# A perceiver block on one core: the residual half `xl` formed after, instead of before, the low half of the GELU output on VectorE

## The chip, the core and the metric

The kernel runs on one core of a Trainium2 chip. A core has engines that run side by side, each with an instruction queue of its own that it works through in order: TensorE (PE in the profile, its weight loads PEld), VectorE (DVE), ScalarE (ACT), GpSimd (POOL) and SyncE (SP). They meet only at semaphores. The metric is the device time of one execution in microseconds, median of the runs.

## The reference

The reference is one layer of a perceiver: 128 sequences of 32 tokens of width 128 attend to 257 context rows each, then to themselves, and then pass through four mixture layers. Only the last part is touched here. Cut to what matters, for 4096 tokens, four layers and four experts per layer:

```python
def _moe_layer(x, rw, rb, g, b, w1, b1, w2, b2):
    logits = einsum('bsh,he->bse', x, rw) + rb
    probs = softmax(logits); vals, idx = top_k(probs, 2)
    vals = vals / vals.sum(axis=-1, keepdims=True)
    xhat = (x - mean(x)) * rsqrt(var(x) + EPS)
    xe = xhat[None] * g[:, None, None, :] + b[:, None, None, :]
    h = gelu(einsum('ebsh,ehf->ebsf', xe, w1) + b1, approximate=False)
    y = einsum('ebsf,efh->ebsh', h, w2) + b2
    comb = einsum('bsk,bske->bse', vals, one_hot(idx, E))
    return einsum('bse,ebsh->bsh', comb, x[None] + y)
x = x + _L0_ffn_ref(_layernorm(x))     # four such layers in a row
```

Every expert is computed for every token, and the unchosen ones are weighted with zero.

## The kernel before, in words

The mixture part begins at about 640 us and lasts to the end. The tokens lie in 32 tiles of 128. A step (`run`, the class `Step`) takes one block of 4 tiles, so 512 tokens, through one layer: 8 blocks times 4 layers are 32 steps, numbered 0 to 31. A step has four units, one for each expert e = 0 to 3. The function `unit` is written once for each engine, and its order of statements is the order of the engine's queue. In the call `unit(u, v, f, third, e, final)`, `u` is the unit whose hidden layer is computed, `v` the unit before it, whose output is computed, `f` the next step, which is being prepared, and `third` the step after that.

Matmuls are in float16 with each operand split into a high and a low half. For a unit, TensorE's `hidden` (L1736) makes twelve matmuls of 512 columns into four banks, ScalarE puts GELU over them (`gf`, L1599) and rounds two banks at a time to `gh` (L1604). The low half `gl` is `gf - gh`: GpSimd forms it for the first two banks (L1586, 1024 columns), and VectorE for the last two in `low_half` (L1649, 1024 columns). TensorE's `outputs` of that unit (L1743, L1754) run one unit later, after the hidden matmuls of the next unit, and VectorE adds the result to the tokens in `combine` (L1663).

Between these, each step prepares the next. At e = 0 VectorE normalises (`xc`, L1637). At e = 1 TensorE transposes into `tbk` (L1766), ScalarE rounds to `xh` (L1609) and VectorE forms the low half `xl` (L1710). Also at e = 1 VectorE works out the deviations of the step after that (`deviations`, L1623 to L53; line L38 is the first small operation behind the statistics). At e = 2 TensorE multiplies with the router's weights (twelve matmuls of four columns, L1775). It waits for `xl` at that point, between the hidden matmuls of unit 2 and the outputs of unit 1:

```python
if f and e == 2:
    pe.wait_ge(d_xl, f.n + 1)
    wait(pe, d_r, RSTEPS * f.n)
```

The steps run through five pieces of code: step 0's preparation, one step that prepares step 1, a loop that prepares steps 2 to 7 (and on VectorE and ScalarE also splits the expert weights of later layers into halves, `low_weights` L1364, L1368), a loop that prepares steps 8 to 23, and one that prepares steps 24 to 29, followed by code without a loop for steps 30 and 31. Ahead of the loop for steps 8 to 23 TensorE waits once for the last split weights. In the preparation of step 31 no deviations are worked out any more.

Of the kernel before, what the change touches and what calls it, by code (L numbers as in the profile page):

```python
# [27 lines left out]
def wait(eng, sem, value):  # L28

    if not isinstance(value, int) or value > 0:  # L30
        eng.wait_ge(sem, value)
# [28 lines left out]
def inverse_deviation(dve, seed, rstd, work, tmp, var, done, base):  # L60

    newton(dve, rstd, work, tmp, done, emit_rstd(dve, seed, rstd, work, var, done, base))
    dve.wait_ge(done, base + RSTD_STEPS)


def build(nc, x, ctx, mask, Wq, bq, Wk, bk, Wv, bv, Wo, bo, W_qkv, b_qkv, W_out, b_out,
# [17 lines left out]
    with ExitStack() as whole:  # L84
# [1385 lines left out]
        with ExitStack() as S:  # L1470
# [98 lines left out]
            with nc.Block() as block:  # L1569
# [46 lines left out]
                def _(dve):  # L1616
                    def deviations(f):

                        base = LNS * f.n
                        mv, rs, rw = mv4[f.m2], rs4[f.m2], rw4[f.m2]  # L1620
                        dve.wait_ge(d_acc, 4 * E * f.n + 4 * E)
                        for k in range(4):
                            dve.bn_stats(st4[:, k, :], hs[:, f.tile(k), :].rearrange("p a c -> p (a c)")).then_inc(d_ln, 1)  # L1623
                        dve.wait_ge(d_ln, base + 4)
                        dve.memset(turn[:, :], 0.0)
                        for k in range(4):
                            dve.bn_aggr(mv[:, k, :], st4[:, k, :]).then_inc(d_ln, 1)
                        dve.wait_ge(d_ln, base + 8)
                        inverse_deviation(dve, seed, rs[:, :], rw[:, :], rt4[:, :], mv[:, :, 1], d_ln, base + 8)

                    def normalise(f, final):

                        mv, rs = mv4[f.m2], rs4[f.m2]
                        dve.wait_ge(d_ln, LNS * f.n + LNS)
                        wait(dve, d_xT, f.n)
                        for k in range(4):
                            dve.tensor_scalar(xc[:, k, :], hs[:, f.tile(k), :].rearrange("p a c -> p (a c)"),  # L1637
                                              mv[:, k, 0:1], rs[:, k:k + 1], ALU.subtract, ALU.mult).then_inc(d_x, 1)
                        if final:

                            blk = bass.ds(4 * f.block, 4)
                            dve.wait_ge(d_x, 4 * f.n + 4)
                            dve.tensor_tensor(hs[:, blk, :], hs[:, blk, :], xs[:, blk, :], ALU.add).then_inc(d_sum, 1)

                    def low_half(u):
                        h = FC // 2
                        dve.wait_ge(d_hi, 2 * u.n + 2)
                        wait(dve, d_y, u.n - 1)
                        dve.scalar_tensor_tensor(gl[u.m2][:, h:FC, :], gf[u.m2][:, h:FC, :], 1.0, gh[u.m2][:, h:FC, :],  # L1649
                                                 ALU.mult, ALU.subtract).then_inc(d_loD, 1)  # L1650

                    def combine(v, final):

                        dve.wait_ge(d_y, v.n + 1)
                        dve.wait_ge(d_acc, 4 * v.n + ACC0)
                        dve.wait_ge(d_comb, v.step.n + 1)
                        if final and v.e == 0:

                            due = v.step.n - LAST + 2
                            dve.wait_ge(d_sum, min(due, NBLK) if isinstance(due, int) else due)  # L1660
                        for k in range(4):
                            t = hs[:, v.step.tile(k), :].rearrange("p a c -> p (a c)")
                            dve.scalar_tensor_tensor(t, yb[v.m2][:, k * D:(k + 1) * D], comb[v.step.m2][:, k, v.e:v.e + 1],  # L1663
                                                     t, ALU.mult, ALU.add).then_inc(d_acc, 1)
# [36 lines left out]
                    def unit(u, v, f, third, e, final):  # L1701
                        if f and e == 0:
                            if not u:
                                deviations(f)
                            normalise(f, final)
                        if third and e == 1:
                            deviations(third)
                        if f and e == 1:
                            dve.wait_ge(d_xh, f.n + 1)
                            dve.tensor_tensor(xl[f.m2][:, :], tbk[:, :], xh[f.m2][:, :], ALU.subtract).then_inc(d_xl, 1)  # L1710
                        if u:
                            low_half(u)
                        if f and e == 2:
                            route(f)
                        if v:
                            combine(v, final)
                        if f and e == 3:

                            dve.tensor_scalar(sel2[:, :, :], sel[:, :, :], 0.5 / WS, None, ALU.mult).then_inc(d_comb2, 1)
                            dve.wait_ge(d_comb2, f.n + 1)  # L1720
                            dve.wait_ge(d_th, f.n + 1)
                            dve.scalar_tensor_tensor(comb[f.m2][:, :, :], th[:, :, :], 1.0, sel2[:, :, :],
                                                     ALU.add, ALU.mult).then_inc(d_comb, 1)
                    steps(dve, unit, low_weights, lead=True)

                @block.tensor
# [83 lines left out]
```

## Time and profile before

| what | value |
|---|---|
| time, median of 3 runs (lowest to highest) | 1398.18 us (1397.28 to 1399.78) |
| profiled execution's own time | 1399.78 us |
| its span in the trace | 1397.8 us |
| granted TensorE clock, mean over the span | 0.965 |
| PE busy | 1293.7 us, 93% |
| DVE busy | 1172.7 us, 84% |
| ACT busy | 1110.5 us, 79% |
| POOL busy | 713.4 us, 51% |

The profile is of the slowest of the three runs; its span is 2.0 us shorter than its time. All times in the trace are microseconds from the start of the span. A row of a timeline gives start, duration, engine, line of the source, operation, what it writes and reads, and in brackets how long the engine sat idle before it and what ended that. A "unit" of the mixture part takes about 5.5 to 6 us, a step about 23.

### The profile page before, as it was taken

How to read it: one execution, taken by the hardware profiler on the slowest of the kernel's cores; microseconds unless marked ns; L12 is line 12 of the kernel's file. 1: busy time of each engine (PE TensorE's matmuls, PEld its weight loads, DVE VectorE, ACT ScalarE, POOL GpSimd, SP SyncE). 2: the span in 40 equal slices, each digit the busy share in tenths (PEclk: the TensorE clock that was granted, in tenths of full speed). 3: DMA queues.
4: the chain of work that ended last, by engine and by line, in shares of the span. 5: the costliest groups of instructions: out<-in, count | busy, mean ns of one | idle time of the engine just before them, and what ended most of it. 6: DMA issues, size and time to landing. Idle time of an engine off the chain costs nothing.

```text
span 1397.8 us, 45708 instructions
## 1 busy us (share of the span) xinstructions
PE 1293.7 (93%) x15671; PEld 983.5 (70%) x15671; DVE 1172.7 (84%) x3413; ACT 1110.5 (79%) x1877; POOL 713.4 (51%) x557
## 2 busy tenths in 40 slices
PE   5898999999997699876999999999999999999998
PEld 3576778778775588853766767777777777777776
DVE  4699989999998679877999988788878887889885
ACT  3598999999996667536898978888888888888886
POOL 7176777777786745451444433333333333333333
PEclk9899999999998579988999999999999999999999
DMA  5885766767762288800000000000000000000000
GB/s 157 225 215 160 189 185 181 199 176 189 190 179 82 42 223 226 208 4 0 3 1 0 0 1 1 0 0 0 0 0 0 0 0 0 2 8 15 8 17 16
DMA packets 196207, 108.54 MB, mean 78 GB/s; under 512 B 89740, under 2 KB 194028, under 8 KB 196076
## 3 DMA queue, kind: packets, MB, share of 16 engines
q1 hardware_dynamic: 122032, 84.65, 21.7%
q10 hardware_dynamic: 74044, 22.17, 7.3%
q8 instruction: 79, 1.29, 0.4%
q14 instruction: 52, 0.43, 0.1%
HBM read 67.62 MB, written 39.03 MB: 76 GB/s over the span
## 4 chain that ended last, share of the span: by engine, by line
PE 46%; DVE 3%; issue 2%; ACT 1%; DVEq 0%; ACTq 0%
PE pair L1754 22%; PE pair L1736 20%; PE pair L1743 2%; PE pair L1775 1%; PE pair L1766 1%; DVE hs L1663 1%; ACT gf L1599 0%; DVE w1p L1364 0%; DVE gl L1649 0%; DVE w2p L1368 0%; DVE rw L38 0%; DVE st L1623 0%; DVE xl L1710 0%; ACT gh L1604 0%; DVE rs L53 0%
## 5 line engine op out<-in xcount | busy, mean ns | idle before, releaser
L1586 POOL TENSOR_TENSOR gl<-gf,gh 128x1024 f16<-128x1024 f32 x128 | 287.2, 2243 | 480.5 <-ACT gh L1604 480.5
L1599 ACT ACTIVATE gf<-pair,b1c 128x512 f32<-128x512 f32 x512 | 326.8, 679 | 97.1 <-PE pair L1736 87.2
L1754 PE MATMUL pair<-w2p,gh 128*128 (+1 forms) x4096 | 357.2, 219 | 0.0
L1754 PE MATMUL pair<-w2p,gl 128*128 (+1 forms) x2048 | 349.6, 219 | 0.0
L1754 PEld LDWEIGHTS pair<-w2p,gh 128*128 128x128 f16 x4096 | 319.8, 98 | 22.7
L404 POOL TENSOR_TENSOR pl<-p,ph 128x1024 f16<-128x1024 f32 x128 | 272.7, 2131 | 119.2 <-ACT ph L461 119.1
L1736 PE MATMUL pair<-xh,w1p 128*128 128x512 f16 x1024 | 327.2, 381 | 2.5 <-DVE w2p L1368 1.7
L1604 ACT ACTIVATE gh<-gf 128x1024 f16<-128x1024 f32 x256 | 270.6, 1057 | 25.4 <-ACT gf L1599 2.4
L1649 DVE SCALAR_TENSOR_TENSOR gl<-gf,gh 128x1024 f16<-128x1024 f32 x128 | 161.6, 1262 | 81.4 <-ACT gh L1604 79.1
L1754 PEld LDWEIGHTS pair<-w2p,gl 128*128 128x128 f16 x2048 | 200.3, 98 | 0.0
L1736 PE MATMUL pair<-xl,w1p 128*128 128x512 f16 x512 | 194.8, 380 | 0.0
L1736 PEld LDWEIGHTS pair<-xh,w1p 128*128 (+1 forms) x1024 | 100.5, 98 | 110.6 <-issue 3.8
L460 ACT ACTIVATE p<-pair 128x512 f32<-128x512 f32 x256 | 158.0, 617 | 23.9 <-PE pair L866 21.8
L461 ACT ACTIVATE ph<-pair 128x512 f16<-128x512 f32 x256 | 160.5, 627 | 0.0
L768 DVE TENSOR_REDUCE mx<-pair 128x4 f32<-128x1024 f32 x128 | 154.0, 1203 | 2.0 <-PE pair L839 0.9
L1663 DVE SCALAR_TENSOR_TENSOR hs<-pair,comb,hs 128x128 f32 (+1 forms) x512 | 143.4, 342 | 1.0 <-PE pair L1754 0.7
L889 PE MATMUL pair<-VX,ph 128*128 128x36 f16 x1024 | 92.3, 180 | 8.7 <-DVE sl L629 5.9
L889 PEld LDWEIGHTS pair<-VX,ph 128*128 128x128 f16 x1024 | 83.8, 97 | 20.4 <-issue 14.6
L890 PE MATMUL pair<-VX,ph 128*128 128x36 f16 x1024 | 91.7, 179 | 0.0
L891 PE MATMUL pair<-VX,pl 128*128 128x36 f16 x1024 | 91.7, 179 | 0.0
L819 PE MATMUL pair<-cT,WkT 128*128 128x512 f32 x128 | 73.0, 652 | 19.7 <-ACT cT L451 12.3
L866 PE MATMUL pair<-QS,KS 98*128 98x128 f16 x1024 | 83.5, 225 | 4.0 <-ACT ph L461 3.1
(237 smaller groups left out, 2462.0 us busy)
## 6 DMA issues: line engine op xcount, KB each, us to landing
KS<-k_parts_dram SPq DMA_DIRECT2D x64, 384.0 KB, 4.5
k_parts_dram<-kh SPq DMA_DIRECT2D x64, 256.0 KB, 2.7
cx<-in_ctx_dram ACTq DMA_DIRECT2D x30, 512.0 KB, 4.6
k_parts_dram<-kl SPq DMA_DIRECT2D x64, 128.0 KB, 3.1
w1p<-in_L_ffn_w_dram SPq DMA_DIRECT2D x8, 512.0 KB, 5.5
w2p<-in_L_ffn_w_dram SPq DMA_DIRECT2D x8, 512.0 KB, 7.4
QS<-q_parts_dram ACTq DMA_DIRECT2D x128, 24.0 KB
Q<-q_parts_dram SPq DMA_DIRECT2D x32, 96.0 KB
```

The lines of the kernel that those rows point to most:

```text
L404: pool.tensor_tensor(pl[n % 4][:, :, :], p32[n % 2][:, :, :], ph[n % 4][:, :, :], ALU.subtract).then_inc(pl_done, 1)
L460: act.activation(p32[n % 2][:, c, :], TB[:, c * 512:(c + 1) * 512], ACT.Exp)
L461: act.activation(ph[n % 4][:, c, :], TB[:, c * 512:(c + 1) * 512], ACT.Exp).then_inc(t_read[c], 1)
L768: dve.tensor_reduce(mx[n // PB % 2][:, :, n % PB], RB[:, :].rearrange("p (g k) -> p g k", g=G), AX.X, ALU.max, negate=True).then_inc(r_rea ...
L889: pe.matmul(o, p_hi, hi, start=(c == 0), stop=False)
L1586: pool.tensor_tensor(gl[u.m2][:, 0:h, :], gf[u.m2][:, 0:h, :], gh[u.m2][:, 0:h, :], ALU.subtract).then_inc(d_loP, 1)
L1599: act.activation(gf[u.m2][:, c, :], hb[c][:, :], ACT.Gelu, scale=1.0 / WS, bias=b1c[:, u.step.expert(u.e), c]).then_inc(d_g, 1)
L1604: act.activation(gh[u.m2][:, c - 1:c + 1, :], gf[u.m2][:, c - 1:c + 1, :], ACT.Copy).then_inc(d_hi, 1)
L1649: dve.scalar_tensor_tensor(gl[u.m2][:, h:FC, :], gf[u.m2][:, h:FC, :], 1.0, gh[u.m2][:, h:FC, :], ALU.mult, ALU.subtract).then_inc(d_loD, 1)
L1663: dve.scalar_tensor_tensor(t, yb[v.m2][:, k * D:(k + 1) * D], comb[v.step.m2][:, k, v.e:v.e + 1], t, ALU.mult, ALU.add).then_inc(d_acc, 1)
L1736: last = pe.matmul(hb[c][:, :], w1p[:, u.step.expert(u.e), part, c * P:(c + 1) * P].rearrange("p a f -> p (a f)"), x[k][u.step.m2][:, :], ...
L1754: last = pe.matmul(yb[v.m2][:, t * D:(t + 1) * D], g[:, c, t * P:(t + 1) * P], w2p[:, le, part, c, :].rearrange("p a h -> p (a h)"), start ...
```

## The change

On VectorE, in the second unit of each step (e = 1), the call `low_half(u)` stands before the two statements that form `xl`, where it stood behind them. No instruction is added, removed or resized, on any engine.

```diff
@@ -1705,11 +1705,11 @@
                             normalise(f, final)
                         if third and e == 1:
                             deviations(third)
+                        if u:
+                            low_half(u)
                         if f and e == 1:
                             dve.wait_ge(d_xh, f.n + 1)
                             dve.tensor_tensor(xl[f.m2][:, :], tbk[:, :], xh[f.m2][:, :], ALU.subtract).then_inc(d_xl, 1)
-                        if u:
-                            low_half(u)
                         if f and e == 2:
                             route(f)
                         if v:
```

VectorE's queue in the loop for steps 8 to 23, at the place where `deviations` ends (its last operation is L53). A sign - is the kernel before, + the changed one; brackets name the semaphores waited for:

```order
 L53 SCALAR_TENSOR_TENSOR rs_0<-rt_0,rs_0 128x4 [waits d_ln]
 L63 REGISTER_ALU
-L1710 TENSOR_TENSOR xl<-pair,xh 128x512 [waits d_xh,d_ln]
-L1647 ISA
-L1649 SCALAR_TENSOR_TENSOR gl<-gf,gh 128x1024 [waits d_y,d_hi]
+L1647 ISA [waits d_ln]
+L1649 SCALAR_TENSOR_TENSOR gl<-gf,gh 128x1024 [waits d_y,d_hi]
+L1712 TENSOR_TENSOR xl<-pair,xh 128x512 [waits d_xh]
 L1655 ISA [waits d_y]
 L1663 SCALAR_TENSOR_TENSOR hs<-pair,comb,hs 128x128 [waits d_comb,d_acc]
```

The operation of 512 columns has moved behind that of 1024 columns, its line number is now 1712, and the register instruction of L1647 stands ahead of both. The pair as a whole keeps its place between the deviations and `combine`.

VectorE's queue in the preparation of step 31, where no deviations stand ahead:

```order
 L1663 SCALAR_TENSOR_TENSOR hs<-pair,comb,hs 128x128 [waits d_comb,d_acc,d_y]
 L1663 SCALAR_TENSOR_TENSOR hs<-pair,comb,hs 128x128 x3
-L1710 TENSOR_TENSOR xl<-pair,xh 128x512 [waits d_xh]
-L1649 SCALAR_TENSOR_TENSOR gl<-gf,gh 128x1024 [waits d_y,d_hi]
+L1649 SCALAR_TENSOR_TENSOR gl<-gf,gh 128x1024 [waits d_y,d_hi]
+L1712 TENSOR_TENSOR xl<-pair,xh 128x512 [waits d_xh]
 L1663 SCALAR_TENSOR_TENSOR hs<-pair,comb,hs 128x128 [waits d_comb,d_sum,d_acc,d_y]
 L1663 SCALAR_TENSOR_TENSOR hs<-pair,comb,hs 128x128 x3
```

The same exchange, directly behind the `combine` of the unit before.

TensorE's queue, which the change leaves as it is, in the loop for steps 8 to 23, where the router's matmuls follow the hidden ones:

```order
L1736 MATMUL pair<-xl,w1p 128x512
L1736 ISA
L1736 MATMUL pair<-xh,w1p 128x512
L1770 REGISTER_ALU
L31 REGISTER_ALU [waits d_xl]
L1775 ISA [waits d_r]
L1775 MATMUL pair<-rwp,xh 128x4
```

The wait for `xl` stands there with nothing behind it let through: the router's matmuls and then the outputs are queued after it.

## Rows read from the trace of the kernel before

**Rows 1.** The page: busy time of each engine, and the chain that ended last, by line.

```profile
PE 1293.7 (93%) x15671; PEld 983.5 (70%) x15671; DVE 1172.7 (84%) x3413; ACT 1110.5 (79%) x1877; POOL 713.4 (51%) x557
...
PE pair L1754 22%; PE pair L1736 20%; PE pair L1743 2%; PE pair L1775 1%; PE pair L1766 1%; DVE hs L1663 1%; ACT gf L1599 0%; DVE w1p L1364 0%; DVE gl L1649 0%; DVE w2p L1368 0%; DVE rw L38 0%; DVE st L1623 0%; DVE xl L1710 0%; ACT gh L1604 0%; DVE rs L53 0%
```

**Rows 2.** Busy time by stretch: PE, PEld, DVE, ACT, POOL, clock, DMA share, GB/s.

```profile
663.00:806.00 143.00, 137.57 (x1573) 99.45 (x1574) 136.12 (x396) 125.96 (x181) 61.45 (x25) 1.00 0.00 1
...
831.00:1178.00 347.00, 344.53 (x3893) 248.91 (x3892) 280.37 (x931) 283.01 (x390) 129.85 (x60) 1.00 0.00 0
1178.00:1338.00 160.00, 159.93 (x1832) 115.95 (x1832) 140.03 (x442) 132.70 (x183) 61.11 (x28) 1.00 0.03 9
```

**Rows 3.** One line's instructions, L1710: count, duration in ns (min/median/max), first and last start.

```profile
L1710 DVE TENSOR_TENSOR xl<-pair,xh x32: 691/691/692, 646.1 to 1357.9; 128x512 f16<-128x512 f32 x32
```

**Rows 4.** Timeline of PE: first router matmul of steps 1, 7, 8, 23, 24, 30, 31.

```profile
663.35 0.20 PE L1775 MATMUL pair<-rwp,xh 128*128 128x4 f16 x2 [1.64 <-DVE xl L1710]
...
805.55 0.20 PE L1775 MATMUL pair<-rwp,xh 128*128 128x4 f16 x2 [0.85 <-DVE xl L1710]
...
830.45 0.17 PE L1775 MATMUL pair<-rwp,xh 128*128 x1 [0.17 <-issue]
...
1177.79 0.18 PE L1775 MATMUL pair<-rwp,xh 128*128 x1 [0.16 <-issue]
...
1200.82 0.20 PE L1775 MATMUL pair<-rwp,xh 128*128 128x4 f16 x2
...
1337.57 0.20 PE L1775 MATMUL pair<-rwp,xh 128*128 128x4 f16 x2
...
1360.26 0.19 PE L1775 MATMUL pair<-rwp,xh 128*128 128x4 f16 x2
```

**Rows 5.** Timeline of DVE around `xl` of step 16.

```profile
1011.16 1.30 DVE L38 SCALAR_TENSOR_TENSOR rw<-mv 128x4 f32<-128x4 f32 x1
...
1014.66 0.69 DVE L1710 TENSOR_TENSOR xl<-pair,xh 128x512 f16<-128x512 f32 x1
1015.27 1.21 DVE L1649 SCALAR_TENSOR_TENSOR gl<-gf,gh 128x1024 f16<-128x1024 f32 x1
1016.40 1.12 DVE L1663 SCALAR_TENSOR_TENSOR hs<-pair,comb,hs 128x128 f32 x4
```

**Rows 6.** Timelines of POOL, ACT and PE in the same stretch.

```profile
1010.31 2.13 POOL L1586 TENSOR_TENSOR gl<-gf,gh 128x1024 f16<-128x1024 f32 x1 [3.14 <-ACT gh L1604]
...
1011.48 1.06 ACT L1604 ACTIVATE gh<-gf 128x1024 f16<-128x1024 f32 x1
...
1015.63 0.18 PE L1775 MATMUL pair<-rwp,xh 128*128 x1 [0.16 <-issue]
```

**Rows 7.** Timelines of four engines, from the router of step 4 to `xl` of step 5.

```profile
734.26 3.19 POOL L1586 TENSOR_TENSOR gl<-gf,gh 128x1024 f16<-128x1024 f32 x1 [2.85 <-ACT gh L1604]
...
734.45 0.20 PE L1775 MATMUL pair<-rwp,xh 128*128 128x4 f16 x2 [0.85 <-DVE xl L1710]
...
736.51 2.01 DVE L1649 SCALAR_TENSOR_TENSOR gl<-gf,gh 128x1024 f16<-128x1024 f32 x1
...
747.78 1.06 ACT L1604 ACTIVATE gh<-gf 128x1024 f16<-128x1024 f32 x1
...
749.60 1.22 DVE L1649 SCALAR_TENSOR_TENSOR gl<-gf,gh 128x1024 f16<-128x1024 f32 x1
...
752.35 2.76 POOL L1586 TENSOR_TENSOR gl<-gf,gh 128x1024 f16<-128x1024 f32 x1 [3.52 <-ACT gh L1604]
...
754.35 0.78 DVE L38 SCALAR_TENSOR_TENSOR rw<-mv 128x4 f32<-128x4 f32 x1
```

**Rows 8.** Timeline of PE where it waits for the last split weights.

```profile
816.11 0.39 PE L1736 MATMUL pair<-xh,w1p 128*128 128x512 f16 x1 [1.70 <-DVE w2p L1368]
```

**Rows 9.** Timeline of DVE: `xl` of step 24 and of step 31.

```profile
1199.99 0.69 DVE L1710 TENSOR_TENSOR xl<-pair,xh 128x512 f16<-128x512 f32 x1
...
1357.90 0.69 DVE L1710 TENSOR_TENSOR xl<-pair,xh 128x512 f16<-128x512 f32 x1 [2.30 <-ACT xh L1609]
```

## The prediction, made before the changed kernel ran

> **What bounds the kernel now.** I read the page first. TensorE is busy 93% of the span, and the chain that ended last runs nearly all through its lines L1754 and L1736 in the mixture part [rows 1]. Both say: look there for idle time of PE, and for what ends it. The change touches VectorE alone, so the question is whether PE ever waits for one of the two operations that trade places.
>
> The busy time by stretch splits the mixture part into stages with different limits [rows 2]. From 831 to 1338 us PE is busy over 99% of the time and VectorE 81 to 88%: PE sets the pace. From 663 to 806 us VectorE is busy for 136.12 of 143 us, so nearly full, and PE for 137.57.
>
> The view of line L1710 gives 32 operations `xl` of 0.69 us [rows 3]. Their one reader is the router's matmul on PE. The timeline of PE gives when the router starts in each step, and so the length of a step [rows 4]: steps 2 to 7 take (805.55 - 663.35)/6 = 23.70 us each, step 8 takes 24.90, steps 9 to 23 take (1177.79 - 830.45)/15 = 23.16, step 24 takes 23.03, steps 25 to 30 take (1337.57 - 1200.82)/6 = 22.79, and step 31 takes 22.69. In steps 1 to 7 the router's row names `xl` as what PE waited for (1.64 us once, 0.85 us in each later one of that stage).
>
> In steps 8 to 23 the profile writes "issue" with 0.16 or 0.17 us. I do not read that as "xl is not waited for". In step 16 `xl` ends at 1014.66 + 0.69 = 1015.35 and the router starts at 1015.63, 0.28 later [rows 5, 6]. In step 24 `xl` ends at 1200.68 and the router starts at 1200.82, 0.14 later [rows 4, 9]. The queue of steps 8 to 23 has a register instruction between the wait and the first router matmul, which fills the other 0.14. So `xl` is the last thing to come in both stages, or has at most 0.15 us to spare. Step 31 is the exception: with no deviations ahead of it, `xl` ends at 1358.59 and the router starts at 1360.26, 1.67 us later [rows 4, 9].
>
> **The change part by part.** Nothing is added or removed; two operations trade places, 31 times (step 0's `xl` has no `low_half` beside it).
>
> *The step's price.* In step 16 the two start 0.61 us apart, and `combine` starts 1.13 us after `gl` [rows 5]. Placed first, `gl` starts where `xl` started, at 1014.66, and `xl` 1.13 later, at 1015.79. Nothing else holds `gl` there: its input `gh` was ready at 1011.48 + 1.06 = 1012.54 [rows 6], 2.1 us before. `xl` then ends at 1016.48, the router starts at 1016.76, and `combine` still starts at 1016.40. What waits behind is PE's whole queue: the router, the outputs of unit 1, the hidden matmuls of unit 3. The register instruction ahead of `gl`, which `xl` used to cover, is no row of the trace; I put it at 0 to 0.1 us and take 0. If `xl` has 0.15 us to spare in steps 8 to 23, the price there is 0.98. So 0.98 to 1.23, taken as 1.13.
>
> *Does it add up from step to step?* It does if the next `xl` hangs on PE and not on a clock of VectorE's own. L38, the first small operation of the deviations, starts at 1011.16 and takes 1.30 us, though it has four columns; it ends at 1012.46, and POOL's `gl` of 2.13 us ends at 1012.44 [rows 5, 6]. VectorE is held there until GpSimd is done, and GpSimd started when `gh` came, which came from PE's hidden matmuls. From L38 on VectorE has no gap up to `xl`. So `xl` stands at a fixed distance behind PE's own work of the same step: when PE is 1.13 us late, so is the next `xl`, and the next wait comes on top. Nothing is made up.
>
> The Trainium skill, "SBUF — State Buffer", section "Who interferes with whom", says that a VectorE instruction with two SBUF inputs and a GpSimd instruction that reads SBUF lock each other out for the whole instruction, and one with a single SBUF input does not. `gl` has two such inputs, `xl` has one and reads the other from PSUM. The trace agrees at `gl`: POOL's took 3.19 us instead of 2.13 beside VectorE's, and VectorE's 2.01 instead of 1.21 beside POOL's [rows 5 to 7]. By that rule `gl` moved forward lets GpSimd go 0.6 us sooner in steps 2 to 7; what that would be worth stands as a rival below.
>
> *Steps 9 to 23 and 24 to 30:* 15 and 7 step lengths, each 1.13 longer: 16.95 + 7.91 = 24.9 us.
>
> *Step 1:* PE already waits 1.64 us for `xl`, which comes 1.13 later: +1.1.
>
> *Steps 2 to 7* have a cover. VectorE is full there and the step length of 23.70 is its own work, which does not grow. PE works 23.70 - 0.85 = 22.85 us of it. Two chains go from a router through PE back to the next one [rows 7]. Through POOL: router 734.45 to POOL's `gl` at 752.35 is 17.90; its 2.13 (unhindered, as in rows 6; the 2.76 holds a wait for VectorE) and 0.02 bring the end of L38; from L38's end, 755.13, to the router at 734.45 + 23.70 = 758.15 are 3.02. With 1.13 added: 24.20. Through ScalarE: `gh` ends at 748.84, so `gl` may start at about 748.87, 14.42 after the router; from `gl` at 749.60 to the router at 758.15 are 8.55; with 1.13: 24.10. The longer one replaces the 23.70: 6 x 0.50 = 3.0 us. The bounds are 0 (VectorE's work stays the longest) and 6 x 1.13 = 6.8.
>
> *Step 8:* PE waits 1.70 us for the last split weights, until 816.11 [rows 8]. They come from VectorE, which is not later against its own `xl`, while the router now starts 1.13 later; so 1.13 of that wait is spent already, and the delay at the next `xl` takes its place. Net 0; it may be -1.7 to +0.8 by how POOL and VectorE meet (1.70 if the wait goes altogether, 0.8 if VectorE is held once as its `gl` in rows 7 was).
>
> *Step 31:* `gl`'s input is ready ahead of `xh` in ScalarE's queue, so `gl` starts by 1357.90 at the latest, `xl` ends by 1357.90 + 1.13 + 0.69 = 1359.72 and releases the router by 1359.86, before 1360.26. Cost 0.
>
> *Sum:* 1.1 + 3.0 + 0 + 24.9 + 0 = 29.0 us on the profiled execution of 1399.78: 1428.8. That execution was 1.6 above the median, so for a median 1398.2 + 29.0 = **1427.2 us**.
>
> **Rivals.**
>
> *The first stage hides it.* VectorE is full in steps 2 to 7, and that speaks for it; the two chains of 24.1 and 24.2 speak against it. Then steps 2 to 7 cost nothing, and the weights' wait of 1.70 in step 8 may go too: 1398.2 + 1.1 + 24.9 - 1.7 = 1422.5.
>
> *The first stage pays in full.* If PE's wait of 0.85 stays whole and 1.13 comes on top, as where PE sets the pace: 1398.2 + 1.1 + 6.8 + 24.9 = 1431.0. Against it: VectorE reaches the `gl` of rows 7 0.73 us after it could have.
>
> *The clock falls.* PE's waits grow to 2.77 us in step 1 and to about 1.3 in each later one. Granted clock is 1.00 (2.4 GHz) through waits of 0.85 in every step and of 1.70 once [rows 2, 4, 8], which speaks against it. If an eighth of each step (22.69/8 = 2.8 us) ran at 1.2 GHz, it would take 2.8 us more, 31 times: about 1514. The Trainium skill, "TensorE: Matmul & The Clock Gate", section "HAM oscillation — how this bites in real kernels", describes such drops in kernels whose matmul bursts are parted by waits.
>
> *Faster, by the port.* GpSimd's `gl` of unit 2 asks for its turn while VectorE's `gl` of unit 1 holds it, and ends late (3.19 for 2.13); it then holds VectorE's next `gl` (2.01 for 1.21) [rows 7]. With `gl` 0.6 us sooner, both end sooner, and VectorE's full step shrinks by about 0.55, six times: 1398.2 - 3.3 = 1394.9. It decides only if the router does not wait for `xl`, so if `xl` had over 1.1 us to spare. It has that in step 31 alone.
>
> *Nothing happens.* `xl` would have to be off the path although 7 routers name it.
>
> **How the numbers follow.** The forecast gets 0.79, the hiding first stage 0.10, the full first stage 0.05, the clock 0.02, faster 0.03, nothing 0.01. The price of 0.98 to 1.23 over 23 steps moves the forecast by -3.5 to +2.3, steps 2 to 8 by -4.8 to +4.5, rarely together; the range 1421.5 to 1432.5 takes in the first two rivals. 0.2% of 1398.2 is 2.8 us, which is about what these runs can tell from no change; by that bound faster 0.03, same 0.01, slower 0.96.
>
> **What would show it.** Step lengths by the router's first matmul: about 24.3 in steps 9 to 23, 23.9 in 25 to 30, 24.2 in 2 to 7, 22.7 in step 31. PE's idle time before the router about 1.3 us in steps 9 to 23, and put down to `xl`, and about 1.4 in steps 2 to 7. L38 ending with POOL's `gl` as before. The router still 0.28 us behind `xl`'s end in steps 8 to 23. POOL's `gl` beside the moved one shorter than 3.19. I am wrong on the mechanism if the step grows by under 0.9 or over 1.3 us in steps 9 to 23, or if L38 no longer ends with POOL's; and wrong on the sum if steps 2 to 7 stay at 23.7 or go to 24.8.

## The result, and the profile after

The changed kernel takes 1441.34 us (median of 4 runs, 1437.91 to 1443.34), the kernel before 1398.01 on the same chip (4 runs, 1397.28 to 1399.78). The ratio is 1.0305, with a 95% interval of 1.0281 to 1.0331. The sign was forecast; the size was not: 43.3 us more, where 29.0 was forecast, and the range ended at 1432.5. The profiled execution of the changed kernel took 1440.04 us, 40.3 more than the one of before.

The page of the changed kernel, to be read beside [rows 1]:

```profile
PE 1298.9 (90%) x15671; PEld 988.7 (69%) x15671; DVE 1156.3 (80%) x3413; ACT 1109.5 (77%) x1877; POOL 704.6 (49%) x557
...
PE 21%; DVE 17%; issue 10%; ACT 5%; DVEq 2%; ACTq 0%
PE pair L1754 11%; PE pair L1736 9%; DVE hs L1663 3%; ACT gf L1599 3%; DVE rw L38 2%; ACT gh L1604 2%; DVE st L1623 2%; DVE xl L1712 1%; DVE xc L1637 1%; DVE rs L53 1%; DVE rt L49 1%; DVE rt L51 1%; PE pair L1775 1%; PE pair L1743 1%; DVE gl L1649 1%
```

The same instructions run in a longer span. In the chain that ended last, L1754 and L1736 of PE had 42% of the span before and have 20% now; the deviations (L38, L49, L51, L53), `hs`, `gf` and `xl` have entered it. The chain no longer stays on PE: in each step it leaves PE and comes back by way of VectorE.

The timeline of PE, to be read beside [rows 4], with the first router matmul of steps 1, 7, 8, 23, 24, 30 and 31:

```profile
663.52 0.22 PE L1775 MATMUL pair<-rwp,xh 128*128 128x4 f16 x2 [2.79 <-DVE xl L1712]
...
817.73 0.20 PE L1775 MATMUL pair<-rwp,xh 128*128 128x4 f16 x2 [1.53 <-DVE xl L1712]
...
842.06 0.18 PE L1775 MATMUL pair<-rwp,xh 128*128 x1 [1.48 <-DVE xl L1712]
...
1209.23 0.17 PE L1775 MATMUL pair<-rwp,xh 128*128 x1 [1.48 <-DVE xl L1712]
1233.57 0.18 PE L1775 MATMUL pair<-rwp,xh 128*128 128x4 f16 x1 [1.34 <-DVE xl L1712]
...
1378.00 0.20 PE L1775 MATMUL pair<-rwp,xh 128*128 128x4 f16 x2 [0.96 <-DVE xl L1712]
...
1400.69 0.17 PE L1775 MATMUL pair<-rwp,xh 128*128 128x4 f16 x1
```

The waits that read 0.17 "issue" before are now 1.48 us, and the profile names `xl`. The differences of these starts are the lengths of the steps:

| steps | before | forecast | after | after - before, all steps of the row |
|---|---|---|---|---|
| 1 | 16.48 | +1.1 | 17.63 | +1.15 |
| 2 to 7, mean | 23.70 | 24.20 | 25.70 | +12.0 |
| 8 | 24.90 | 24.90 | 24.33 | -0.6 |
| 9 to 23, mean | 23.16 | 24.29 | 24.48 | +19.8 |
| 24 to 30, mean | 22.83 | 23.96 | 24.11 | +9.0 |
| 31 | 22.69 | 22.69 | 22.69 | 0 |

The sum is 41.4; the first router stood 1.0 us earlier than in the profile of before, which leaves the 40.3. Of the 12.4 us by which the mixture part is off the 29.0, steps 2 to 7 hold 9.0, steps 9 to 30 hold 3.9, and step 8 takes 0.6 off.

The stretches of the changed kernel show one of the reasons in the column after POOL, the granted clock. First steps 2 to 7 one by one, then steps 9 to 23, then a part of step 5:

```profile
663.50:689.60 26.10, 24.27 (x260) 17.75 (x260) 20.36 (x65) 19.87 (x28) 9.05 (x5) 0.94 0.01 2
689.60:715.70 26.10, 24.52 (x262) 18.17 (x263) 19.69 (x67) 20.87 (x30) 8.69 (x5) 0.93 0.01 2
715.70:740.70 25.00, 22.83 (x261) 16.50 (x262) 22.86 (x67) 21.53 (x32) 9.99 (x5) 1.00 0.00 1
740.70:766.70 26.00, 24.46 (x261) 18.11 (x261) 19.78 (x67) 20.47 (x30) 8.61 (x5) 0.93 0.00 0
766.70:791.70 25.00, 22.85 (x260) 16.49 (x260) 22.90 (x67) 21.54 (x32) 10.00 (x5) 1.00 0.00 0
791.70:817.70 26.00, 24.48 (x260) 18.12 (x260) 19.78 (x67) 20.47 (x30) 8.59 (x5) 0.93 0.00 0
842.10:1209.20 367.10, 344.88 (x3900) 249.12 (x3900) 279.48 (x931) 283.39 (x391) 127.97 (x61) 1.00 0.00 0
741.90:745.30 3.40, 3.40 (x36) 3.40 (x34) 3.09 (x13) 0.63 (x2) 0.04 (x1) 0.50 0.00 0
```

In four of the six steps the mean clock is 0.93 or 0.94, because it stands at 0.50 (1.2 GHz) for 3.4 us, as in the last row. These four steps take 26.0 to 26.1 us and PE is busy 24.3 to 24.5 of them; the two at full clock take 25.0, and PE is busy 22.8 with the same matmuls. So a fall costs PE 1.6 us. The steps themselves differ by only 1.0, because the two at full clock have 0.54 us of another kind in them, which the part on why the prediction was wrong takes up. In all of [rows 2] the clock was 1.00.

The second reason is in the timeline of VectorE and its neighbours in step 16 (start, duration, idle time before it in brackets):

```profile
1031.20 2.13 POOL L1586 TENSOR_TENSOR gl<-gf,gh 128x1024 f16<-128x1024 f32 x1 [3.14 <-ACT gh L1604]
1032.06 1.29 DVE L38 SCALAR_TENSOR_TENSOR rw<-mv 128x4 f32<-128x4 f32 x1
...
1035.36 0.16 DVE L53 SCALAR_TENSOR_TENSOR rs<-rt,rs 128x4 f32<-128x4 f32 x1
1035.74 1.23 DVE L1649 SCALAR_TENSOR_TENSOR gl<-gf,gh 128x1024 f16<-128x1024 f32 x1 [0.22 <-DVE rs L53]
1036.88 0.69 DVE L1712 TENSOR_TENSOR xl<-pair,xh 128x512 f16<-128x512 f32 x1
1037.48 1.12 DVE L1663 SCALAR_TENSOR_TENSOR hs<-pair,comb,hs 128x128 f32 x4
1037.85 0.18 PE L1775 MATMUL pair<-rwp,xh 128*128 x1 [1.48 <-DVE xl L1712]
```

`xl` starts 1.14 us behind `gl`, ends at 1037.57, and the router starts 0.28 later, all as worked out from [rows 5, 6]. New is the 0.22 us of idle time ahead of `gl`: from the start of the last L53 to `gl` it is 0.38, while the small operations stand 0.20 apart. L38 still ends (1033.35) with POOL's `gl` (1033.33).

### The profile page after: what moved, and what is told of

The parts are those of the page before. It is cut to its first block, busy times and chain, and to the rows that moved or that the text cites. A ratio compares the mean times of both kernels' runs of the same rounds, so it can differ in the third digit from the quotient of the medians.

```text
span 1438.2 us, 45679 instructions
## 1 busy us (share of the span) xinstructions
PE 1298.9 (90%) x15671; PEld 988.7 (69%) x15671; DVE 1156.3 (80%) x3413; ACT 1109.5 (77%) x1877; POOL 704.6 (49%) x557
## 3 DMA queue, kind: packets, MB, share of 16 engines
q8 instruction: 80, 1.31, 0.4%
## 4 chain that ended last, share of the span: by engine, by line
PE 21%; DVE 17%; issue 10%; ACT 5%; DVEq 2%; ACTq 0%
PE pair L1754 11%; PE pair L1736 9%; DVE hs L1663 3%; ACT gf L1599 3%; DVE rw L38 2%; ACT gh L1604 2%; DVE st L1623 2%; DVE xl L1712 1%; DVE xc L1637 1%; DVE rs L53 1%; DVE rt L49 1%; DVE rt L51 1%; PE pair L1775 1%; PE pair L1743 1%; DVE gl L1649 1%
## 5 line engine op out<-in xcount | busy, mean ns | idle before, releaser
L1586 POOL TENSOR_TENSOR gl<-gf,gh 128x1024 f16<-128x1024 f32 x128 | 278.4, 2175 | 530.6 <-ACT gh L1604 530.6
L1754 PE MATMUL pair<-w2p,gh 128*128 (+1 forms) x4096 | 363.3, 221 | 0.0
L1754 PE MATMUL pair<-w2p,gl 128*128 (+1 forms) x2048 | 355.3, 221 | 0.0
L1754 PEld LDWEIGHTS pair<-w2p,gh 128*128 128x128 f16 x4096 | 323.9, 99 | 22.9 <-issue 0.3
L1736 PE MATMUL pair<-xh,w1p 128*128 128x512 f16 x1024 | 326.8, 380 | 1.2 <-ACT gf L1599 1.2
L1649 DVE SCALAR_TENSOR_TENSOR gl<-gf,gh 128x1024 f16<-128x1024 f32 x128 | 158.0, 1234 | 140.5 <-ACT gh L1604 132.2
L1754 PEld LDWEIGHTS pair<-w2p,gl 128*128 128x128 f16 x2048 | 202.5, 99 | 0.0
L1736 PE MATMUL pair<-xl,w1p 128*128 128x512 f16 x512 | 194.8, 380 | 0.0
L1736 PEld LDWEIGHTS pair<-xh,w1p 128*128 (+1 forms) x1024 | 100.5, 98 | 109.0 <-ACT gf L1599 2.7
```

What stands on the lines that cost most here:

```text
L1586: pool.tensor_tensor(gl[u.m2][:, 0:h, :], gf[u.m2][:, 0:h, :], gh[u.m2][:, 0:h, :], ALU.subtract).then_inc(d_loP, 1)
L1736: last = pe.matmul(hb[c][:, :], w1p[:, u.step.expert(u.e), part, c * P:(c + 1) * P].rearrange("p a f -> p (a f)"), x[k][u.step.m2][:, :], ...
L1754: last = pe.matmul(yb[v.m2][:, t * D:(t + 1) * D], g[:, c, t * P:(t + 1) * P], w2p[:, le, part, c, :].rearrange("p a h -> p (a h)"), start ...
```

## The experiments

"The mixture part" below is the time from the first router matmul of step 0 to that of step 31 in the profiled execution: 713.4 us before, 754.8 after. It leaves out what comes ahead of it, whose length differs between profiled executions by up to 5 us (step 0's router stands at 642.8 to 648.0).

### The trade in steps 2 to 7 alone, and in all others

On the kernel before, a flag picks the place (the second kernel has `not` in front of the flag):

```diff
+swapped = unit_flags["splits"]
+if u and swapped:
+    low_half(u)
 if f and e == 1:
     ... xl ...
-if u:
+if u and not swapped:
     low_half(u)
```

> The two operations trade places only in the preparation of steps 2 to 7 (where expert weights are split); all others are as before. Theory (lock chain plus register instruction plus clock): steps 2 to 7 grow by about 12 us as in the full change, of which about 7 us are four stretches at a granted clock of 0.5 and about 5 us the longer chain through PE; step 8 loses 0.6 to 1.7 us of its wait for weights; total 1398 + 11 = about 1409, mean clock of 663 to 818 us below 0.98. Rival (only the chain I priced at 0.50 a step): 1398 + 3 = 1401, clock 1.00. Rival (cost is spread evenly over all 30 steps): 1398 + 43 x 6/30 = 1407, without a clock drop.

> The two operations trade places everywhere except in steps 2 to 7. Theory: steps 9 to 23 take 24.48 us, 25 to 30 24.1, clock 1.00 there; 1 + 22 x 1.32 = 30 us over the kernel before: about 1428. The rival that steps influence each other across stages would give another step length than 24.48 in steps 9 to 23.

Steps 2 to 7 alone: 1407.81 against 1399.13, ratio 1.0063 (1.0038 to 1.0087). All others: 1431.27, ratio 1.0223 (1.0196 to 1.0251). The mixture parts are 8.9 and 30.8 us longer. Steps of both kernels, the first line of the first kernel, the others of the second:

```profile
661.30:812.80 151.50, 140.38 (x1561) 102.19 (x1562) 131.97 (x396) 125.96 (x180) 58.02 (x25) 0.98 0.00 1
```

```profile
665.50:807.40 141.90, 137.12 (x1561) 98.99 (x1562) 131.75 (x394) 124.03 (x177) 58.72 (x25) 1.00 0.00 1
833.60:1200.60 367.00, 344.77 (x3900) 249.22 (x3900) 279.72 (x931) 283.23 (x391) 128.08 (x61) 1.00 0.00 0
```

Where `low_half` is not moved, steps 2 to 7 keep their 142 us at full clock. Where only these are moved, they take 151.5 and the clock falls again, in two of these steps and in step 8, here after router waits of 2.17, 1.65 and 1.65 us (the last one is the fall in step 8), and not after ones of 2.18, 1.91, 1.64 and 1.54. The trade in the other steps costs by itself what it costs in the whole change: 367.0 against 367.1 in steps 9 to 23. So the two stages are two prices, and the first stage does not hide anything. They meet in step 8 alone, which is 0.25 us shorter in the first kernel, 1.3 longer in the second and 0.6 shorter in the whole change.

### PE kept busy ahead of its wait

On the changed kernel, six matmuls without a use stand ahead of the wait for `xl` in steps 2 to 7. To make room for them, the wait for `xl` comes behind the wait for `d_r`, and that in all steps:

```diff
-pe.wait_ge(d_xl, f.n + 1)
 ... wait for d_r ...
+if unit_flags["splits"]:
+    for _ in range(6):
+        pe.matmul(lbk[:, :], ident16[:, :], pick[:, 0:4, :]..., start=True, stop=True)
+pe.wait_ge(d_xl, f.n + 1)
```

> The changed kernel with six extra matmuls of 512 columns on TensorE, into a bank that the router then overwrites, put in front of the wait for xl in steps 2 to 7 only; they take about 1.3 us of a wait of 1.5 to 2.2 us, so they cost no time of their own. Theory (PE's idle time lets the clock fall to 1.2 GHz in four stretches of that stage): the clock stays 1.00 from 663 to 818 us, the four stretches at half speed go, and the time falls by about 7 us, from 1441 to about 1434. Rival (the extra time of that stage comes from how GpSimd and VectorE hold each other up): no change, 1441. If the fillers themselves delay the router: 1441 to 1444.

1432.87 against 1399.13, ratio 1.0233 (1.0209 to 1.0257). The mixture part is 4.8 us shorter than after the change: 750.0 for 754.8. Steps 3 to 7 give 4.9 of it, 123.2 us for 128.1. First these steps (with 2.6 us of step 8), then step 2, whose wait of 2.86 us at its start comes ahead of the first filled one:

```profile
687.20:813.00 125.80, 123.31 (x1380) 87.85 (x1381) 115.29 (x336) 107.36 (x154) 49.23 (x21) 1.00 0.00 1
661.00:687.20 26.20, 25.77 (x266) 18.60 (x266) 20.17 (x65) 19.77 (x28) 8.87 (x5) 0.93 0.01 3
```

More work on PE, and less time: the clock stays at 1.00 in steps 3 to 7, which held three of the four falls.

The two waits in their new order have an effect of their own, which the steps without added matmuls show. In step 16:

```profile
1030.56 0.68 DVE L1715 TENSOR_TENSOR xl<-pair,xh 128x512 f16<-128x512 f32 x1
...
1031.43 0.33 PE L1782 MATMUL pair<-rwp,xh 128*128 x2 [1.39 <-DVE xl L1715]
```

The router starts 0.19 us behind the end of `xl` where it was 0.28, and steps 9 to 23 take 24.39 us for 24.48; in steps 2 to 7 the distance is 0.06 for 0.13. That gives 1.6 us in steps 9 to 30, while step 8 takes 1.4 back. Of the 4.9 us of steps 3 to 7 about 0.4 are the new order too, so three falls are 4.5 to 4.9 us: 1.5 to 1.6 us each. The steps are now 24.43 and 24.96 us by turns.

### The wait that the register instruction carries

The deviations end with a wait of VectorE for its own result. It used to be followed by `xl`; the register instruction of `low_half` came behind `xl`, beside its 0.69 us. Now the register instruction follows the wait and carries it, and `gl` comes behind both. This kernel drops the wait, on the changed kernel:

```diff
-inverse_deviation(dve, seed, rs[:, :], rw[:, :], rt4[:, :], mv[:, :, 1], d_ln, base + 8)
+newton(dve, rs[:, :], rw[:, :], rt4[:, :], d_ln,
+       emit_rstd(dve, seed, rs[:, :], rw[:, :], mv[:, :, 1], d_ln, base + 8))
```

> The changed kernel without the wait of VectorE for the end of its own last deviation step, which the next user waits for anyway. Theory (in the loops the register instruction of L1647 stands behind that wait and so costs 0.18 us per step uncovered): gl starts 0.20 us after the start of the last small operation instead of 0.38, steps 9 to 23 take 24.30 instead of 24.48, total 1441 - 28 x 0.18 = about 1436. Rival (the 0.18 is the register instruction itself, wait or none): no change, 1441.

1432.64 against 1399.13, ratio 1.0242 (1.0219 to 1.0264). The timeline of VectorE in step 16:

```profile
1028.51 0.16 DVE L53 SCALAR_TENSOR_TENSOR rs<-rt,rs 128x4 f32<-128x4 f32 x1
1028.71 1.23 DVE L1650 SCALAR_TENSOR_TENSOR gl<-gf,gh 128x1024 f16<-128x1024 f32 x1
1029.85 0.68 DVE L1713 TENSOR_TENSOR xl<-pair,xh 128x512 f16<-128x512 f32 x1
```

`gl` starts 0.20 us behind L53 where it was 0.38, and steps 9 to 23 take 24.30 us for 24.48. The difference of 0.18 is the whole gap. The straight-line step 30 of the changed kernel shows it from the other side: there the register instruction is absent, the wait is still there, and `gl` comes 0.19 us behind L53:

```profile
1375.93 0.16 DVE L53 SCALAR_TENSOR_TENSOR rs<-rt,rs 128x4 f32<-128x4 f32 x1
1376.12 1.22 DVE L1649 SCALAR_TENSOR_TENSOR gl<-gf,gh 128x1024 f16<-128x1024 f32 x1
```

That step is 23.81 us against 22.69 before: 1.12, the forecast's price without the gap. So neither the wait alone nor `gl` costs the 0.18, but the wait on a register instruction, which nothing covers now. The mixture part is 6.4 us shorter than after the change: 3.8 of it in steps 9 to 30 is the gap. Steps 2 to 7 are 4.0 us shorter, with the gap gone and two falls of the clock in place of four (after waits of 1.67 and 1.99, and not after ones of 2.66 and 1.99), and step 8 takes 1.6 back. Without the gap, steps 9 to 23 cost 1.14 us each over the kernel before and steps 24 to 30 7.9 us together: the forecast's 1.13 and 7.91.

### Both taken away

Both edits together, on the changed kernel.

> The changed kernel with both: six filler matmuls ahead of the wait in steps 2 to 7, and without VectorE's wait for its last deviation step. Theory: the two causes are independent, steps 2 to 7 take about 24.7 us (24.25 to 24.8), steps 9 to 23 take 24.3 or less, no stretch at half clock after 670 us; total about 1427 to 1430, against 1441 for the full change and near the 1427 that the chain alone gives. Rival (another cause beside these two in steps 2 to 7): over 25 us a step there.

1427.79 against 1398.56, ratio 1.0207 (1.0182 to 1.0232), the mixture part 29.8 us longer than before the change. Steps 2 to 7, at full clock throughout:

```profile
661.50:808.60 147.10, 144.90 (x1597) 102.44 (x1597) 133.41 (x395) 124.70 (x178) 56.85 (x25) 1.00 0.00 1
```

Without the two things that the forecast had at nothing, the total comes to its 1427.2 and close to its 29.0. Part of that is luck, as the parts show: +1.1 in step 1, +4.9 in steps 2 to 7 (forecast 3.0), +0.8 in step 8 (0), +15.6 in steps 9 to 23 (16.95), +7.4 in steps 24 to 30 (7.9). Steps 9 to 30 are low because of the waits in their new order, 0.10 us a step against the kernel without the last wait (24.20 for 24.30). With 0.10 in these 22 steps and 0.07 in steps 2 to 7 put back, I estimate 32 to 33 us for the two causes taken away alone, so 3 to 4 more than forecast, nearly all of it in steps 2 to 8.

Step 2 takes 24.42 us here, after a router wait of 2.73, and no fall follows; the same step with a fall took 26.24 in the kernel with filled waits alone. Of these 1.8 us the gap is 0.18, which leaves 1.6 for the fall.

### Longer waits elsewhere

Do waits make the clock fall, or is it something of steps 2 to 7? On the changed kernel, `xl` is computed twice in all other steps:

```diff
 if f and e == 1:
     dve.wait_ge(d_xh, f.n + 1)
+    if not unit_flags["splits"]:
+        dve.tensor_tensor(xl[f.m2][:, :], tbk[:, :], xh[f.m2][:, :], ALU.subtract).then_inc(d_twice, 1)
+        dve.wait_ge(d_twice, ...)
     dve.tensor_tensor(xl[f.m2][:, :], tbk[:, :], xh[f.m2][:, :], ALU.subtract).then_inc(d_xl, 1)
```

> The changed kernel with xl computed twice in every step but 2 to 7, which makes PE wait about 0.8 us longer there, some 2.3 us instead of 1.48. Theory (PE's waits of about 2 us and more let the clock fall in some steps, those of 1.5 do not): stretches at a granted clock of 0.50 appear between 840 and 1400 us, and the time grows by more than the 24 x 0.8 = 19 us of the second xl. Rival (the stage from 663 to 818 us loses its clock for another reason than the length of the wait): clock stays 1.00 from 840 us on, 1441 + 19 = 1460.

1482.94 against 1398.56, ratio 1.0589 (1.0562 to 1.0615). The router now waits 2.20 to 2.22 us in steps 9 to 23. Two of these steps:

```profile
898.70:925.40 26.70, 24.54 (x260) 18.02 (x260) 18.52 (x64) 18.67 (x27) 8.42 (x5) 0.94 0.00 0
925.50:950.60 25.10, 22.95 (x260) 16.57 (x260) 19.93 (x64) 18.88 (x27) 8.48 (x5) 1.00 0.00 1
```

11 of the 15 steps are of the first kind (26.8 us) and 4 of the second (25.2), again 1.6 us apart, though each has the same wait. At 1.48 us none of the 15 steps had a fall. So the falls follow PE's waits and not the stage, and a wait 0.72 us longer brings them where there were none. The length of a wait does not decide it alone: the longest one of a step that kept its clock is 3.65 us, in the third kernel of "`xl` moved forward" below. Which of the steps with such a wait gets a fall, the runs do not settle.

### The lock between GpSimd and VectorE

The forecast has the delay add up because L38 is held until GpSimd's `gl` ends. Two kernels try that. The first, on the kernel before, replaces L38 and its neighbours by forms in which the first reads one SBUF operand:

```diff
-inverse_deviation(dve, seed, rs[:, :], rw[:, :], rt4[:, :], mv[:, :, 1], d_ln, base + 8)
+dve.tensor_scalar(rw[:, :], mv[:, :, 1], EPS, None, ALU.add).then_inc(d_ln, 1)
+dve.wait_ge(d_ln, base + 9)
+... the two integer operations of the first guess, as before ...
+newton(dve, rs[:, :], rw[:, :], rt4[:, :], d_ln, base + 11)
```

> The kernel before, with L38's operation of two SBUF inputs written as one with a single input (add of a constant to the same numbers). Theory (GpSimd holds the first small operation with two SBUF inputs): in steps 8 to 23 the rewritten one takes about 0.16 us instead of 1.30 to 1.67, and the next, which has two inputs, is held instead and again ends with GpSimd's gl; step length unchanged at 23.16, total 1398. Rival (the first operation behind the statistics waits for VectorE's own pipeline): the rewritten one takes over 1 us as well.

1400.17 us in one run, against 1399.79. The expectation missed: the operation with one input took as long as the one with two. That is what its rival said, by which the first operation behind the statistics waits for VectorE's own pipeline. POOL's `gl` and VectorE's row in step 16:

```profile
1010.93 2.14 POOL L1586 TENSOR_TENSOR gl<-gf,gh 128x1024 f16<-128x1024 f32 x1 [3.13 <-ACT gh L1604]
...
1011.79 1.30 DVE L1629 TENSOR_SCALAR rw<-mv 128x4 f32<-128x4 f32 x1
1013.13 0.16 DVE L1631 TENSOR_TENSOR rs<-rw,seed 128x4 int32<-128x4 int32 x1
```

It ends at 1013.09 and POOL's at 1013.07. The Trainium skill, "SBUF — State Buffer", section "Who interferes with whom", counts `tensor_scalar` among the operations that can take the port pair shared with GpSimd, also with one input; the forecast's short form of that section leaves this out. By that rule the lock can still act in this kernel, and the trace agrees as far as it goes, as both operations end within 0.02 us. As a test between lock and rival the kernel decides nothing: the end of both at one time speaks for the lock, the length of 1.30 fits either, and the step lengths (23.15) could not move.

The second kernel, on the changed one, halves GpSimd's operation: it leaves out the low half of the second bank of its columns, and PE reads the first bank twice.

```diff
-pool.tensor_tensor(gl[u.m2][:, 0:h, :], gf[u.m2][:, 0:h, :], gh[u.m2][:, 0:h, :],
+pool.tensor_tensor(gl[u.m2][:, 0:1, :], gf[u.m2][:, 0:1, :], gh[u.m2][:, 0:1, :],
```

> The changed kernel with GpSimd's gl cut from 1024 columns to 512 (the second bank's low half is left out, and TensorE multiplies the first bank's in its place, so matmuls and their number are the same). Theory (the next xl hangs on GpSimd's gl, which holds VectorE at L38): GpSimd's operation takes about 1.07 us instead of 2.13, L38 ends about 1.06 us sooner, PE's wait in steps 9 to 23 falls from 1.48 to about 0.4 and the step from 24.48 to about 23.4; total about 1441 - 22 x 1.06 - a few us in steps 2 to 7 = 1410 to 1418. Rival (L38 waits for something of VectorE's own): L38 keeps its 1.3 to 1.7 us, the step its 24.48.

1409.59 us in one run, against 1401.44 in one run of the kernel before. POOL and VectorE in one step, and then all of L38 from 842 to 1209 us (count, busy us, mean ns, idle us before):

```profile
1015.36 1.16 POOL L1586 TENSOR_TENSOR gl<-gf,gh 128x512 f16<-128x512 f32 x1 [4.11 <-ACT gh L1604]
1015.86 0.68 DVE L38 SCALAR_TENSOR_TENSOR rw<-mv 128x4 f32<-128x4 f32 x1
```

```profile
L38 DVE SCALAR_TENSOR_TENSOR rw<-mv 128x4 f32<-128x4 f32 x16 | 10.7, 669 | 0.5
```

In the changed kernel the same view has L38 at

```profile
L38 DVE SCALAR_TENSOR_TENSOR rw<-mv 128x4 f32<-128x4 f32 x15 | 22.4, 1490 | 0.5
```

GpSimd's operation is 0.97 us shorter (2.13 to 1.16), steps 9 to 23 are 0.97 shorter (24.48 to 23.51), and PE's wait falls from 1.48 to 0.51. L38 is the same operation behind the same statistics and takes half as long, which the rival of VectorE's own pipeline does not allow. (The opening says that the engines meet only at semaphores; GpSimd and VectorE also meet in such holds.) An operation on an engine that is busy half of the span is on the path in full. This is the chain: router, hidden matmuls, `gh`, GpSimd's `gl`, L38, the small operations, `gl`, `xl`, router.

### `xl` moved forward

If steps 8 to 23 wait for `xl` even before the change, an earlier `xl` must win there. On the kernel before, `xl` goes in between the small operations of the deviations; in a second kernel also without the last wait; in a third not in steps 2 to 7:

```diff
-def newton(dve, rstd, work, tmp, done, base):
+def newton(dve, rstd, work, tmp, done, base, between=None):
+        if k == 1 and between:
+            between()
...
-    deviations(third)
-if f and e == 1:
+    deviations(third, low_x if f else None)
+if f and e == 1 and not third:
```

> The kernel before, with xl formed earlier instead of later: inside the deviations, behind the first of their three iterations, some 1.2 us sooner. Theory (PE waits for xl in steps 1 to 30, by 0.33 us in steps 8 to 23, though the profile calls that issue): steps 9 to 23 take 22.8 to 22.9 instead of 23.16, steps 25 to 30 take 22.7 to 22.8, step 1 gains about 1 us, steps 2 to 7 stay at 23.7 since VectorE is full there; total 1398 - 7 = 1391. Rival (the 0.16 us of idle time is the sequencer's own): steps 9 to 23 stay at 23.1, total 1396 to 1398.

> As the run with xl early, and without VectorE's wait for its last deviation step. Theory: gl starts 0.18 us sooner in the loops; that is worth something only where VectorE is full, in steps 2 to 7 (23.5 instead of 23.7, 1 us in all), and nothing in steps 9 to 30; total about 1390. Rival: no difference, 1391.

> xl inside the deviations in all steps but 2 to 7, which stay as in the kernel before. Theory: steps 2 to 7 take 23.7 and keep their clock, steps 9 to 31 take 22.68 as with xl early everywhere; step 1 gains about 0.5; total 1398 - 15 x 0.48 - 0.35 - 6 x 0.11 - 0.5 = about 1389. Rival (what is gained in steps 9 to 23 comes back elsewhere): 1395 to 1398.

The first two bring nothing: 1400.88 (12 runs) against 1398.56, ratio 1.0006 (0.9991 to 1.0021), and 1398.76, ratio 0.9996 (0.998 to 1.0012). The third is faster than both kernels of this case: 1393.44 (10 runs) against 1399.79, ratio 0.9963 (0.9947 to 0.9979). Of the first, steps 9 to 23, then 2 to 7, then what PE waited for from 663 to 842 us (in total, times, longest):

```profile
839.60:1180.00 340.40, 340.40 (x3909) 248.75 (x3908) 305.54 (x931) 284.73 (x391) 131.34 (x60) 1.00 0.00 0
660.70:811.70 151.00, 140.62 (x1560) 100.84 (x1561) 140.04 (x397) 125.36 (x180) 57.10 (x24) 0.98 0.00 1
```

```profile
PE pair L1760 <- DVE gl L1653: 10.5, 6, 2.3
```

From step 9 on a step takes 22.68 us for 23.16 in both, with PE busy 100%. In steps 2 to 7, where VectorE is nearly full, the work that `xl` overtakes holds PE instead: the outputs' matmuls wait for VectorE's `gl`, and the clock falls again. Those steps take 151.0 us for 142.2 and step 8 27.9 for 24.9, which is more than the 8.5 us that the other steps gain.

The third kernel leaves steps 2 to 7 alone and keeps most. Its step 2 still is 26.96 us, 3.3 more than before, for 0.4 that step 1 gained. The rows at its end (PE, GpSimd, VectorE), and then a stretch around it:

```profile
688.59 0.20 PE L1784 MATMUL pair<-rwp,xh 128*128 128x4 f16 x2 [3.65 <-DVE xl L1715]
...
685.60 2.12 POOL L1591 TENSOR_TENSOR gl<-gf,gh 128x1024 f16<-128x1024 f32 x1 [2.00 <-ACT gh L1609]
...
685.61 2.12 DVE L55 SCALAR_TENSOR_TENSOR rs<-rt,rs 128x4 f32<-128x4 f32 x1
```

```profile
650.00:740.00 90.00, 81.96 (x924) 58.39 (x923) 81.19 (x229) 77.89 (x110) 37.25 (x15) 1.00 0.01 1
```

The last small operation ahead of `xl` is of four columns, 0.16 us elsewhere. Here it starts 0.01 us behind GpSimd's `gl` and ends with it, so `xl` comes 1.96 us later: GpSimd was ready ahead of `xl` where before it was ready behind it (686.86, with `xl` at 686.23). The other 1.3 us of the step I can't place. And the clock stays at 1.00, although PE waits 3.65 us.

## Why the prediction was wrong

**The clock: the step that failed, and the larger one.** The forecast had no term for it and gave the rival 0.02, because the clock stayed at 1.00 through waits of 0.85 in each step and of 1.70 once [rows 2, 4, 8]. The waits to come were longer: 2.77 in step 1 by its own working, and behind it 1.5 to 2.2 in fact. Rows of shorter waits cannot vouch for those. Four falls at 1.5 to 1.6 us are 6.0 to 6.4 us. The rival's size failed as well: it had a fall in each step and 1514 us, and there were none in the 15 steps with waits of 1.48. The Trainium skill, "TensorE: Matmul & The Clock Gate", section "A second HAM failure mode: psum-queue depth-cycling", describes a clock that goes between half and full because PE idles for short times between groups of matmuls. By that, steps with such waits are at risk; the traces agree, with 0.50 for 3.4 us in four of six steps, and filling the waits took it away.

**The register instruction: a term that was mis-sized.** "0 to 0.1, take 0" measured 0.18 us, in 28 steps 5.0 us. It was taken for a plain instruction; in its new place it carries the deviations' last wait. The price of a step is 1.13 + 0.18 = 1.31 (measured 1.32 in steps 9 to 23, outside the 0.98 to 1.23 of the forecast and just beyond the 1.3 that it named as the sign of a wrong mechanism), and 1.12 in the one moved step without that instruction.

**Steps 2 to 7, apart from the clock.** At 25.70 a step they also passed the 24.8 that the forecast named as the sign of a wrong sum. The chain of 24.20 with 0.18 on top makes 24.38; steps without a fall take 24.50 or 25.02 us (both in the kernel with the trade in steps 2 to 7 alone, and 25.02 in the changed one). The longer ones are those where the forecast's "unhindered" 2.13 us of POOL's `gl` does not hold. In step 4 of the changed kernel, POOL's and VectorE's rows:

```profile
733.65 2.67 POOL L1586 TENSOR_TENSOR gl<-gf,gh 128x1024 f16<-128x1024 f32 x1 [3.61 <-ACT gh L1604]
733.65 0.68 DVE L1368 SCALAR_TENSOR_TENSOR w2p<-w2p  x1
...
735.56 0.78 DVE L38 SCALAR_TENSOR_TENSOR rw<-mv 128x4 f32<-128x4 f32 x1
```

The split of the weights on VectorE starts with it and holds it for 2.67 - 2.13 = 0.54 us, and L38 ends with it (736.34, POOL's 736.32). In steps 4 and 6 that is 1.1 us. With it, the 12.0 us of this stage are 3.0 (forecast), 1.1 (6 x 0.18), 1.1, 6.0 to 6.4 (clock), and 0.4 to 0.8 that I can't place.

**Step 8** came out at -0.6 for 0, within its bounds of -1.7 to +0.8. With the trade in all steps but 2 to 7 it was +1.3, beyond them. The traces tell the two apart. In that kernel PE's wait for the last split weights is as long as in [rows 8]:

```profile
817.94 0.39 PE L1742 MATMUL pair<-xh,w1p 128*128 128x512 f16 x1 [1.69 <-DVE w2p L1368]
```

So step 8 pays the full 1.31. In the changed kernel this wait is gone altogether: the last split is done 7.7 us behind step 7's router, where it was 9.9 before. The forecast's net of 0 took 1.13 of the 1.70 as spent; in fact all 1.70 went and 1.31 came, which makes -0.4 of the -0.6. The kernels without the gap, or with filled waits, have the wait again (1.35 to 1.60 us).

**What held.** The reading of "issue" as a wait for `xl` (an earlier `xl` made the steps 0.48 us shorter; 0.16 of it had been idle time in the rows, the rest lay in PE's busy time). The price of 1.13 for the trade itself, the router 0.28 us behind `xl`, L38 ending with GpSimd, the delay that adds up step by step, 1.1 in step 1 and nothing in step 31. The total of 1427.79 with both missing causes taken away matches too, but by parts that make up for each other.

Two readings of the forecast were off without weight. It calls the router the one reader of `xl`; the hidden matmuls of the next step read it as well (`pair<-xl,w1p` in TensorE's queue), but later. And its terms for steps 2 to 8 make -4.7 to +4.6, where it wrote -4.8 to +4.5.

**What stays open.** Whether a fall comes in a given step: it came after waits of 1.65 us and not after ones of 2.66, 2.73, 2.77 and 3.65. In the fastest kernel, 1.3 us of step 2. And, in the single runs of the kernels with a changed L38 and a halved GpSimd operation, the total time is known less well than the step lengths.

## What to carry over

When an operation moves, look at the waits that move with it: a wait that a register instruction carries cost 0.18 us per step as soon as no other operation covered it. When a change makes TensorE wait longer than it waits anywhere in the trace, the trace's full clock says nothing on what comes: give the fall a chance and a price, or fill the wait with matmuls. And read the time from router to router (any fixed point of the step), not the idle time, as one stage can pay in three ways at once. When a total comes out as forecast, look at its parts all the same.

## What the chip showed that was not expected

- TensorE's granted clock stood at 0.50 for 3.4 us after single waits of 1.65 to 2.86 us in steps of about 25 us in which PE is otherwise busy. Each such stretch cost 1.5 to 1.6 us. It came in 4 of 6 steps (waits of 2.79, 1.85, 2.17 and 2.16; not after the two of 1.54), in 11 of 15 with waits of 2.2, and in none of 15 with 1.48. Waits of 2.66, 2.73, 2.77 and 3.65 had none behind them.
- Six matmuls without a use, ahead of the wait in steps 2 to 7, made steps 3 to 7 faster: 123.2 us for 128.1.
- The order of two waits ahead of the router's matmul, the one that comes last now directly in front of it, was worth 0.09 us a step in steps 9 to 23.
- A `tensor_scalar` of 4 columns with one SBUF input was held beside GpSimd as long as the form with two (mean 1482 and 1476 ns).
- What GpSimd's operation held was L38, the first small operation, in steps 9 to 23, and the last small one ahead of `xl` in step 2 of the fastest kernel, for 2.12 us.
